# The first x1 tile waits for merged attention weights block by block, and the next low-rank matmuls come one tile later

## The chip, the cores and the metric

The kernel runs on one core of a Trainium2 chip. The metric is the device time of one execution in microseconds, as the median of several.

## What is computed

Cut to what matters; `x` has 2 x 1024 tokens of 512 values, `_dequant` looks 4-bit codes up in a table and scales them by block.

```python
xn = _layernorm(x)
# attention part: linear, so its four weights can be merged into one matrix
q, k, v = (_lin_lora(xn, _dequant(codes_attn[j], scales_attn[j]), lora_A_h[j], lora_B_attn[j]) for j in (0, 1, 2))
attn = (q + k + v) / 3.0
x1 = xn + _lin_lora(attn, _dequant(codes_attn[3], scales_attn[3]), lora_A_h[3], lora_B_attn[3])
g = _lin_lora(x1, _dequant(codes_gu[0], ...), lora_A_h[4], lora_B_gu[0])   # 512 -> 1792
u = _lin_lora(x1, _dequant(codes_gu[1], ...), lora_A_h[5], lora_B_gu[1])
d = _lin_lora(_silu(g) * u, _dequant(codes_down, ...), lora_A_down, lora_B_down)
s = x1 + d
# s is gated by the silu of a two-of-three mixture of experts on xn
out = x + s * _silu(_L0_ffn_ref(xn, ...))
```

## The kernel before

The kernel first normalises and transposes the tokens, then runs the chosen experts, and meanwhile ScalarE and VectorE decode the attention weights. TensorE merges these into one 512 x 512 matrix, C, in four blocks of 128 rows; ScalarE writes the high float16 half of each block and VectorE the low half, into `cpair`. The x1 stage then multiplies C with the normalised tokens: 16 tiles of 128 x 512 in two passes of eight, each tile four blocks of three matmuls (high x high, high x low, low x high), summed in one of four PSUM banks. ScalarE and VectorE split each tile into its two halves in `x1T`, and beside that they decode the weight units 1 and 2 of the gate, up and down matrices (`unit_step`); the low-rank part of a unit (`unit_lora`) is a group of TensorE matmuls whose result VectorE adds. `unit_lora(i + 1, (0, 1))` waits for VectorE's last sum of the unit before, and x1 tile number t waits for VectorE's low half of tile t - 4, whose bank it takes. Once all 16 tiles are split, the stage of `gate_up` and `down` begins, which fills the rest of the kernel.

Of the kernel before, what the change touches and what calls it, by code (L numbers as in the profile page):

```python
# [26 lines left out]
KT = D // P  # L27
# [60 lines left out]
def build(nc, x, attn_codes, attn_scales, attn_scales_o, unit_codes, unit_scales, lora_bt, lora_a,  # L88
# [3 lines left out]
    with ctx:  # L92
# [3 lines left out]
        def sem(name):  # L96
            return ctx.enter_context(nc.semaphore(name))
# [147 lines left out]
        c_ready = sem("c_ready")  # L245
# [80 lines left out]


        tiles_before = [NCH * sum(n for _, n in GROUPS[:g]) for g in range(len(GROUPS))]

        def ring(v, n):  # L330
# [297 lines left out]
        def _(vec):  # L628
            vector = nc.vector

            for e, (_, bias) in enumerate(NF4_TERMS):
                vector.memset(tbias[:, 0, e:e + 1], bias)
                vector.memset(tbias[:, 1, e:e + 1], bias * WS)
# [13 lines left out]
            for w in range(2):  # L647
                vec.sem_inc(w_ready[w], 1)

            arrives = {t: q for q, (t, _) in enumerate(X_LOADS)}  # L650

            def stats(t):
# [336 lines left out]
        def _(pe):  # L989
            mm = nc.tensor.matmul  # L990

            def three(dst, stationary, moving, first, last):

                mm(dst, stationary(0), moving(0), start=first, stop=False)  # L994
                mm(dst, stationary(0), moving(1), start=False, stop=False)  # L995
                return mm(dst, stationary(1), moving(0), start=False, stop=last)  # L996
# [74 lines left out]
            def unit_lora(u, pieces):  # L1071

                for k in pieces:

                    pe.wait_ge(usum, 3 * u + (4 if k == 2 else 3))
                    if k < 2:
                        for i in range(KT):
                            last = mm(ps[:, UBA + k, i * P:(i + 1) * P], s_au[:, k, i * P:(i + 1) * P],  # L1078
                                      s_bu[:, k, col(u * P, P)], start=True, stop=True)
                    else:  # L1080
                        last = mm(ps[:, UBA, :], s_ad[:, col(u * P, P)], s_bd, start=True, stop=True)
                    last.then_inc(uba_ps, 1)
# [13 lines left out]
                mm(ps[:, i, i * P:(i + 1) * P], ident[:, :], ident3[:, :], start=False, stop=True).then_inc(c_ps, 1)  # L1096


            pe.wait_ge(c_ready, KT)
            with pe.Fori(0, 2) as i:  # L1100
                for t in range(8):
                    c, o = t // KT, t % KT
                    pe.wait_ge(x1_ready, 8 * i + t + 1)
                    for k in range(KT):
                        last = three(ps[:, t % 4, :], lambda h: cpair[:, h, k, o * P:(o + 1) * P],
                                     lambda h: xnT[:, h, k, bass.ds(i * (2 * CH) + c * CH, CH)], k == 0, k == KT - 1)
                    last.then_inc(x1_ps, 1)
                    if t == 0:
                        unit_lora(i + 1, (0, 1))
                    if t == 5:  # L1110
                        unit_lora(i + 1, (2,))
# [114 lines left out]
```

## Time and profile before

| | before |
|---|---|
| time, median of 3 (lowest to highest) | 771.13 us (770.07 to 771.2) |
| span of the profiled execution | 767.1 us |
| busy: TensorE / VectorE / ScalarE | 717.6 us (94%) / 536.8 us (70%) / 400.9 us (52%) |
| mean granted TensorE clock | 0.977 |
| chain that ended last, by engine | PE 86%, DVE 6%, DMA 3%, ACT 2% |
| x1 stage | about 265 to 311 us of the span |

The profile and the timed executions are different ones, and the span runs from the first to the last instruction, so it lies a little under the times. PE is TensorE's matmuls, PEld its weight loads, DVE is VectorE, ACT is ScalarE. Positions are microseconds from the start of the span.

### The profile page before, as it was taken

How to read it: one execution, taken by the hardware profiler on the slowest of the kernel's cores; microseconds unless marked ns; L12 is line 12 of the kernel's file. 1: busy time of each engine (PE TensorE's matmuls, PEld its weight loads, DVE VectorE, ACT ScalarE, POOL GpSimd, SP SyncE). 2: the span in 40 equal slices, each digit the busy share in tenths (PEclk: the TensorE clock that was granted, in tenths of full speed). 3: DMA queues.
4: the chain of work that ended last, by engine and by line, in shares of the span. 5: the costliest groups of instructions: out<-in, count | busy, mean ns of one | idle time of the engine just before them, and what ended most of it. 6: DMA issues, size and time to landing. Idle time of an engine off the chain costs nothing.

```text
span 767.1 us, 11654 instructions
## 1 busy us (share of the span) xinstructions
PE 717.6 (94%) x3514; PEld 333.1 (43%) x3514; DVE 536.8 (70%) x907; ACT 400.9 (52%) x649; POOL 10.0 (1%) x11
## 2 busy tenths in 40 slices
PE   3159999999999899999999999999999999999997
PEld 3143444343444344445554444444444444444443
DVE  6489849777497899577678677767767676145757
ACT  3188858377583477547665645535455362122222
POOL 4000000000000000000000000000000000000000
PEclk9559999999999999999999999999999999999999
DMA  9552132151201521111121111111111130023232
GB/s 212 115 195 96 30 98 69 58 219 41 85 0 66 180 72 67 56 56 55 55 82 55 57 55 43 39 56 55 56 50 33 55 137 0 1 111 131 81 117 110
DMA packets 32790, 60.33 MB, mean 79 GB/s; under 512 B 5096, under 2 KB 5480, under 8 KB 32688
## 3 DMA queue, kind: packets, MB, share of 16 engines
q1 hardware_dynamic: 31568, 53.92, 21.9%
q0 software_dynamic: 1184, 5.96, 3.2%
q8 instruction: 16, 0.26, 0.1%
q14 instruction: 22, 0.18, 0.1%
HBM read 51.48 MB, written 8.39 MB: 78 GB/s over the span
## 4 chain that ended last, share of the span: by engine, by line
PE 86%; DVE 6%; DMA 3%; ACT 2%; issue 1%; SPq 1%; DVEq 0%; ACTq 0%
PE ps L994 27%; PE ps L996 27%; PE ps L995 27%; DMA reg_b<-in_x 3%; PE ps L1095 1%; PE ps L1064 1%; PE ps L1138 1%; PE ps L1078 1%; DVE suma L761 1%; DVE reg_a L677 1%; ACT term L475 1%; DVE bst L656 1%; SPq L343 0%; PE ps L1046 0%; PE ps L1047 0%
## 5 line engine op out<-in xcount | busy, mean ns | idle before, releaser
L475 ACT ACTIVATE term<-codes,tbias 128x512 f32<-128x512 int32 x290 | 190.3, 714 | 13.1 <-DMA codes<-in_unit_codes 12.4
L994 PE MATMUL ps<-reg_b,reg_c 128*128 (+1 forms) x448 | 169.8, 379 | 1.6 <-DVE reg_b L907 1.6
L995 PE MATMUL ps<-reg_b,reg_c 128*128 (+1 forms) x448 | 169.8, 379 | 0.0
L996 PE MATMUL ps<-reg_b,reg_c 128*128 (+1 forms) x448 | 169.8, 379 | 0.0
L761 DVE SCALAR_TENSOR_TENSOR suma<-term,suma 128x512 f32<-128x512 f32 x174 | 119.5, 687 | 16.5 <-ACT term L475 14.3
L915 DVE SCALAR_TENSOR_TENSOR reg_d<-ps,reg_d 128x512 f32<-128x512 f32 x56 | 38.6, 690 | 113.2 <-PE ps L996 106.4
L580 ACT ACTIVATE reg_d<-reg_d 128x512 f16<-128x512 f32 x56 | 35.4, 632 | 113.3 <-DVE reg_d L915 113.3
L994 PE MATMUL ps<-reg_c,reg_d 128*128 128x512 f16 x224 | 84.9, 379 | 0.0
L996 PE MATMUL ps<-reg_c,reg_d 128*128 128x512 f16 x224 | 84.9, 379 | 0.0
L995 PE MATMUL ps<-reg_c,reg_d 128*128 128x512 f16 x224 | 84.9, 379 | 0.0
L576 ACT ACTIVATE reg_d<-ps 128x512 f32<-128x512 f32 x56 | 33.3, 595 | 76.2 <-PE ps L996 76.1
L994 PEld LDWEIGHTS ps<-reg_b,reg_c 128*128 128x128 f16 x448 | 43.8, 98 | 54.9 <-DVE reg_b L907 2.1
L996 PEld LDWEIGHTS ps<-reg_b,reg_c 128*128 128x128 f16 x448 | 43.8, 98 | 52.8
L995 PEld LDWEIGHTS ps<-reg_b,reg_c 128*128 128x128 f16 x448 | 43.8, 98 | 52.8
L547 ACT ACTIVATE reg_c<-suma 128x512 f32 (+1 forms) x42 | 26.3, 626 | 58.5 <-DVE suma L884 58.0
L994 PE MATMUL ps<-reg_a,reg_b 128*128 x128 | 49.2, 384 | 0.5 <-ACT reg_d L522 0.5
L995 PE MATMUL ps<-reg_a,reg_b 128*128 x128 | 49.0, 383 | 0.0
L996 PE MATMUL ps<-reg_a,reg_b 128*128 x128 | 49.0, 383 | 0.0
L994 PE MATMUL ps<-reg_b,reg_d 128*128 128x512 f16 x128 | 48.8, 382 | 0.0
L995 PE MATMUL ps<-reg_b,reg_d 128*128 128x512 f16 x128 | 48.5, 379 | 0.0
L996 PE MATMUL ps<-reg_b,reg_d 128*128 128x512 f16 x128 | 48.5, 379 | 0.0
L920 DVE TENSOR_TENSOR reg_d<-reg_d 128x512 f16<-128x512 f32 x56 | 38.5, 687 | 11.1 <-ACT reg_d L580 11.1
(141 smaller groups left out, 895.8 us busy)
## 6 DMA issues: line engine op xcount, KB each, us to landing
codes<-in_unit_codes SPq DMA_DIRECT2D x42, 256.0 KB, 2.7
scl<-in_unit_scales SPq DMA_DIRECT2D x84, 128.0 KB, 2.9
reg_b<-in_w SPq DMA_DIRECT2D x9, 1024.0 KB, 5.1
codes<-in_attn_codes SPq DMA_DIRECT2D x16, 256.0 KB, 2.7
m_store<-reg_c POOLq DMA_DIRECT2D x2, 2048.0 KB, 8.0
reg_e<-m_store SPq DMA_DIRECT2D x12, 256.0 KB, 4.5
reg_e<-in_x SPq DMA_DIRECT2D x12, 256.0 KB, 4.4
out<-reg_e SPq DMA_DIRECT2D x12, 256.0 KB, 2.4
```

Source lines behind the costliest of these rows:

```text
L475: nc.scalar.activation(term[:, e, :], codes_k, ACT.Relu, bias=tbias[:, ws, e:e + 1], scale=NF4_TERMS[e][0] * (WS if ws else 1.0)).then_inc ...
L547: nc.scalar.activation(units[:, col(slot, 1), 0, k * PC:(k + 1) * PC].rearrange("p a n -> p (a n)"), suma[:, k, :], ACT.Copy).then_inc(uhi, 1)
L576: nc.scalar.activation(sgate[:, r, :], ps[:, GATE, :], ACT.Silu, scale=1.0 / WS).then_inc(silu_done, 1)
L580: nc.scalar.activation(hffn[:, r, 0, :], h32[:, r % 2, :], ACT.Copy).then_inc(h_hi, 1)
L656: vector.bn_stats(bst[:, t, :], xs[:, t, :]).then_inc(stats_step, 1)
L677: vector.tensor_tensor(xnT[:, 1, :, t * P:(t + 1) * P], ps[:, t % TBANKS, :].rearrange("p (k t) -> p k t", k=KT), xnT[:, 0, :, t * P:(t + ...
L761: ins = vector.scalar_tensor_tensor(a, term[:, step, :], NF4_CAPS[step - 1] * factor, other, ALU.min, ALU.add)
L915: vector.scalar_tensor_tensor(h32[:, r % 2, :], ps[:, UP, :], 1.0 / WS, sgate[:, r, :], ALU.mult, ALU.mult).then_inc(h_ready32, 1)
L920: vector.tensor_tensor(hffn[:, r, 1, :], h32[:, r % 2, :], hffn[:, r, 0, :], ALU.subtract).then_inc(h_ready, 1)
L994: mm(dst, stationary(0), moving(0), start=first, stop=False)
L995: mm(dst, stationary(0), moving(1), start=False, stop=False)
L996: return mm(dst, stationary(1), moving(0), start=False, stop=last)
```

## The change

The wait for all four blocks of C ahead of the x1 stage goes. In its place the first tile of each pass waits ahead of each block for that block alone. The low-rank matmuls of pieces 0 and 1 of the next unit come behind the second tile of the pass and no longer behind the first.

```diff
-            pe.wait_ge(c_ready, KT)
             with pe.Fori(0, 2) as i:
                 for t in range(8):
                     c, o = t // KT, t % KT
                     pe.wait_ge(x1_ready, 8 * i + t + 1)
                     for k in range(KT):
+                        if t == 0:
+                            pe.wait_ge(c_ready, k + 1)
                         last = three(ps[:, t % 4, :], lambda h: cpair[:, h, k, o * P:(o + 1) * P],
                                      lambda h: xnT[:, h, k, bass.ds(i * (2 * CH) + c * CH, CH)], k == 0, k == KT - 1)
                     last.then_inc(x1_ps, 1)
-                    if t == 0:
+                    if t == 1:
                         unit_lora(i + 1, (0, 1))
                     if t == 5:
                         unit_lora(i + 1, (2,))
```

## Rows read from the trace of the kernel before

**Rows 1.** Timeline of TensorE, 264 to 312 us: start us, us, engine, line, [idle before <-releaser].

```profile
264.98 0.39 PE L994 MATMUL ps<-reg_a,cpair 128*128 x1 [1.71 <-DVE cpair L896]
...
268.84 0.62 PE L1078 MATMUL ps<-stack 128*128 x8 [1.09 <-DVE suma L884]
...
311.48 0.39 PE L994 MATMUL ps<-reg_b,reg_c 128*128 128x512 f16 x1 [1.65 <-DVE reg_b L907]
```

**Rows 2.** Timeline of VectorE in the same stretch.

```profile
285.21 0.68 DVE L761 SCALAR_TENSOR_TENSOR suma<-term,suma 128x512 f32<-128x512 f32 x1
286.11 0.69 DVE L907 SCALAR_TENSOR_TENSOR reg_b<-ps,reg_b 128x512 f32 x1 [0.21 <-ACT reg_b L569]
286.72 0.68 DVE L761 SCALAR_TENSOR_TENSOR suma<-term,suma 128x512 f32<-128x512 f32 x1
...
309.95 0.68 DVE L763 SCALAR_TENSOR_TENSOR suma<-codes,suma 128x512 f32<-128x512 int32 x1
310.73 0.69 DVE L907 SCALAR_TENSOR_TENSOR reg_b<-ps,reg_b 128x512 f32 x1
```

## The prediction

> Around the change TensorE, VectorE and ScalarE hand over to each other, and TensorE is not alone in setting the pace. It idles 1.71 us ahead of the first x1 tile and another 1.09 us ahead of the low-rank matmuls behind it [rows 1]. One x1 tile is twelve matmuls 0.215 us apart, 2.58 us.
>
> With the change the first tile starts behind the merge matmuls, at about 263.3 us instead of 264.98; its first three blocks last 1.9 us, so the fourth is ready when it is wanted. The second tile then fills most of the wait up to 268.84, and TensorE enters the third tile one tile, 2.58 us, earlier. That is the most that the change could give.
>
> I expect most of it to be lost before the stage ends. TensorE leaves the stage only when VectorE has written the last low half, which starts at 310.73 and releases it at 311.48 [rows 1, 2]. VectorE starts operations 0.6 us apart nearly throughout this stage [rows 2], and its work does not shrink; the unit's sum that releases the low-rank matmuls is not moved either. Only where VectorE waits for a tile does it gain: 0.30 us ahead of the one at 286.11 (0.90 us spacing instead of 0.60), 0.18 ahead of the last one (0.78 instead of 0.60) [rows 2]. I take both sizes in both passes as an estimate, 0.96 us at most, less some for waits between VectorE and ScalarE in the same places: 0.8 us. TensorE's final wait of 1.65 us [rows 1] grows instead. Behind the stage TensorE is the limit, so the 0.8 us stays.
>
> The strongest way to end slower: a TensorE that idles less is granted a lower clock for some microseconds behind the stage, or the new per-block waits break the overlap of weight load and matmul, giving about 773 us.
>
> Predicted 770.3 us, range 769.0 to 771.6; faster by over 0.2% 0.13, within 0.2% 0.80, slower by over 0.2% 0.07.

## The result and the profile after

The changed kernel is slower, by a quarter of a per cent.

| | before | after |
|---|---|---|
| time, median (lowest to highest) | 771.11 us (770.05 to 771.92), 12 executions | 772.42 us (770.81 to 774.16), 12 executions |
| ratio after / before, 95% interval | | 1.0023 (1.0014 to 1.0031) |
| profiled execution: time / span | not recorded / 767.1 us | 773.63 us / 772.0 us |
| busy TensorE / VectorE / ScalarE | 717.6 / 536.8 / 400.9 us | 719.7 / 536.3 / 399.7 us |
| mean granted clock, profiled execution | 0.977 | 0.970 |

VectorE and ScalarE are busy as long as before, within 0.5 and 1.2 us. TensorE has the same 3514 matmuls and is busy 2.1 us longer. The page of the changed kernel shows the granted clock at 8 tenths in the slice from 309 to 328 us (the seventeenth digit), where the kernel before has a 9, which stands for 90% or more. (The fourth digit, 58 to 77 us, also fell from 9 to 8; that lies ahead of the change.)

```profile
span 772.0 us, 11656 instructions
...
PE 719.7 (93%) x3514; PEld 333.1 (43%) x3514; DVE 536.3 (69%) x907; ACT 399.7 (52%) x649; POOL 10.0 (1%) x11
...
PEclk9558999999999999899999999999999999999999
```

TensorE's waits in the changed kernel, over the whole span (total us, times, longest us): the wait for `cpair` is gone, the one ahead of the low-rank matmuls (L1078) fell from 1.6 to 0.4 us, and the one for the last x1 tile rose from 1.6 to 3.9 us.

```profile
PE ps L994 <- DVE reg_b L907: 3.9, 1, 3.9
...
PE ps L1078 <- DVE suma L884: 0.4, 1, 0.4
```

TensorE's timeline answers to [rows 1]. The first line is the low-rank group of pass one. The second is the last x1 matmul, the third the first `gate_up` matmul, released 3.86 us after the last x1 matmul ended. The lines behind it stand 0.426 us apart where those of the kernel before stand 0.215 apart, up to 319.38.

```profile
271.67 0.62 PE L1078 MATMUL ps<-stack 128*128 x8 [0.39 <-DVE suma L884]
...
309.20 0.38 PE L996 MATMUL ps<-reg_a,cpair 128*128 x1
313.44 0.61 PE L994 MATMUL ps<-reg_b,reg_c 128*128 128x512 f16 x1 [3.86 <-DVE reg_b L907]
313.85 0.63 PE L995 MATMUL ps<-reg_b,reg_c 128*128 128x512 f16 x1
314.27 0.63 PE L996 MATMUL ps<-reg_b,reg_c 128*128 128x512 f16 x1
...
318.54 0.63 PE L994 MATMUL ps<-reg_b,reg_c 128*128 128x512 f16 x1
318.96 0.58 PE L995 MATMUL ps<-reg_b,reg_c 128*128 128x512 f16 x1
319.38 0.38 PE L996 MATMUL ps<-reg_b,reg_c 128*128 128x512 f16 x1
319.60 0.38 PE L994 MATMUL ps<-reg_b,reg_c 128*128 128x512 f16 x1
```

The same stretch by windows of the changed kernel (length, busy time of the engines, then PEclk, the DMA share and GB/s). The clock is at 1.00 in all windows from 264 to 309 us. It falls at about 312.5 us, when TensorE has been idle for 3.0 us, and returns at about 319.4 us: 6.8 us at 0.50, of which TensorE works 5.9 us.

```profile
core 0: us, PE busy (x) PEld busy (x) DVE busy (x) ACT busy (x) POOL busy (x), PEclk, DMA share, GB/s
300.00:309.00 9.00, 9.00 (x44) 4.03 (x43) 8.97 (x16) 7.03 (x13) 0.00 (x0) 1.00 0.19 58
309.60:312.60 3.00, 0.00 (x0) 0.00 (x0) 3.00 (x6) 1.11 (x2) 0.00 (x0) 0.99 0.43 122
312.60:313.40 0.80, 0.00 (x0) 0.00 (x0) 0.80 (x3) 0.00 (x0) 0.00 (x0) 0.50 0.64 164
313.40:319.00 5.60, 5.56 (x14) 1.99 (x15) 1.97 (x3) 0.80 (x2) 0.00 (x0) 0.50 0.33 98
319.00:321.50 2.50, 2.50 (x12) 1.10 (x11) 0.00 (x0) 1.71 (x2) 0.00 (x0) 0.93 0.00 0
321.50:330.00 8.50, 8.50 (x64) 4.82 (x63) 3.66 (x6) 4.80 (x8) 0.00 (x0) 1.00 0.01 2
```

VectorE's timeline answers to [rows 2]. The spacings of 0.90 and 0.78 us are now 0.60 and 0.61, and the stage's last low half starts at 312.71.

```profile
266.77 0.69 DVE L896 SCALAR_TENSOR_TENSOR cpair<-ps,cpair 128x512 f16<-128x512 f32 x1 [1.17 <-ACT cpair L560]
...
288.04 0.68 DVE L761 SCALAR_TENSOR_TENSOR suma<-term,suma 128x512 f32<-128x512 f32 x1
288.64 0.68 DVE L907 SCALAR_TENSOR_TENSOR reg_b<-ps,reg_b 128x512 f32 x1
...
312.10 0.68 DVE L763 SCALAR_TENSOR_TENSOR suma<-codes,suma 128x512 f32<-128x512 int32 x1
312.71 0.68 DVE L907 SCALAR_TENSOR_TENSOR reg_b<-ps,reg_b 128x512 f32 x1
...
321.74 0.69 DVE L915 SCALAR_TENSOR_TENSOR reg_d<-ps,reg_d 128x512 f32<-128x512 f32 x1 [5.41 <-PE ps L996]
```

Positions of two executions can't be subtracted as they stand, since everything ahead of the change ended at another time. So the span is cut at three VectorE operations that both kernels have: the last low half of C, the last low half of x1, and the first hidden tile (L915). The kernel before has them at 263.94, 310.73 and 316.87 us.

| us | before | after | difference |
|---|---|---|---|
| start to last low half of C (code not touched) | 263.94 | 266.77 | +2.83 |
| to last low half of x1 | 46.79 | 45.94 | -0.85 |
| to first hidden tile | 6.14 | 9.03 | +2.89 |
| to the end | 450.23 | 450.26 | +0.03 |

The first line lies ahead of every changed instruction and varies from one execution to another (see below). What the change did is -0.85 + 2.89 = +2.04 us.

### The profile page after: what moved, and what is told of

Read it like the earlier page. It is cut to its first block, busy times and chain, and to the rows that moved or that the text cites. A ratio compares the mean times of both kernels' runs of the same rounds, so it can differ in the third digit from the quotient of the medians.

```text
span 772.0 us, 11656 instructions
## 1 busy us (share of the span) xinstructions
PE 719.7 (93%) x3514; PEld 333.1 (43%) x3514; DVE 536.3 (69%) x907; ACT 399.7 (52%) x649; POOL 10.0 (1%) x11
## 4 chain that ended last, share of the span: by engine, by line
PE 86%; DVE 5%; DMA 3%; ACT 2%; issue 1%; SPq 1%; DVEq 0%; ACTq 0%
PE ps L994 27%; PE ps L995 27%; PE ps L996 27%; DMA reg_b<-in_x 3%; PE ps L1095 1%; PE ps L1064 1%; PE ps L1139 1%; ACT term L475 1%; PE ps L1078 1%; DVE reg_a L677 1%; DVE suma L761 1%; DVE bst L656 1%; SPq L343 0%; PE ps L1046 0%; PE ps L1047 0%
## 5 line engine op out<-in xcount | busy, mean ns | idle before, releaser
L915 DVE SCALAR_TENSOR_TENSOR reg_d<-ps,reg_d 128x512 f32<-128x512 f32 x56 | 38.6, 689 | 116.3 <-PE ps L996 109.4
```

The lines of the kernel that those rows point to most:

```text
L915: vector.scalar_tensor_tensor(h32[:, r % 2, :], ps[:, UP, :], 1.0 / WS, sgate[:, r, :], ALU.mult, ALU.mult).then_inc(h_ready32, 1)
```

## The experiments

The theory: the x1 stage does end 0.85 us earlier, but TensorE is now idle for 3.86 us ahead of `gate_up`, the granted clock falls to half in that gap, and coming back costs 2.9 us. The rivals: the per-block waits, or moving the low-rank matmuls, cost time by themselves. The four kernels were timed on one chip beside the kernel before, whose median there was 770.78 us over 27 executions; the changed kernel itself was not timed again there, so its 1.0023 is that of the result above. The kernels of the experiments had 11, 10, 10 and 4 executions, in the order below, and each has one trace.

### The gap filled with matmuls of no use

```diff
+            for n in range(9):
+                mm(ps[:, 4, :], cpair[:, 0, n % KT, 0:P], xnT[:, 0, n % KT, 0:CH], start=True, stop=True)
             pe.wait_ge(x1_ready, 4 + 16)
             gate_up(0, 0, 0)
```

> The changed kernel, plus nine 128x512 matmuls of no use into an idle bank, placed between the last x1 tile and TensorE's final wait of the x1 stage; at 0.215 us apart they fill about 1.9 of the 3.86 us in which TensorE stood idle there. They add work and remove none. Theory (the long idle gap lets the granted clock fall to 0.5 just behind it, which costs 2.9 us, and the stage itself ends about 0.85 us earlier than before): the clock stays at 1.00 behind the gap, no matmul of the next stage lies 0.425 us from its neighbour, and the time is about 0.8 us below the kernel before, ratio 0.999, some 2 us below the changed kernel. Rival (the clock is innocent; the per-block waits, or something earlier in the kernel, cost the time): still about 1.0023, as the changed kernel, or more, since work was added.

Measured: 770.26 us (769.46 to 772.68), ratio 0.9997 (0.9986 to 1.0008). The interval holds the expected 0.999 and lies apart from the 1.0014 to 1.0031 of the changed kernel: 2.0 us (0.26%) came back by adding work. It also holds 1, so the times alone do not show the 0.8 us below the kernel before that were expected. TensorE's timeline of this kernel, across the gap, with the last filler matmuls first:

```profile
309.80 1.03 PE L1166 MATMUL ps<-reg_a,cpair 128*128 128x512 f16 x4
312.75 0.39 PE L994 MATMUL ps<-reg_b,reg_c 128*128 128x512 f16 x1 [1.92 <-DVE reg_b L907]
312.97 0.38 PE L995 MATMUL ps<-reg_b,reg_c 128*128 128x512 f16 x1
313.19 0.38 PE L996 MATMUL ps<-reg_b,reg_c 128*128 128x512 f16 x1
```

The gap is 1.92 us, and the matmuls behind it stand 0.215 us apart at once. The stage took 45.93 us and the way to the first hidden tile 6.13 us, so 0.87 us less than before in all. The theory holds, the rival does not.

A busy DMA does not slow the matmuls by itself either: in the kernel before (first line) the DMA engines had a share of 0.75 while the matmuls stood 0.215 us apart at a clock of 1.00, and in the changed kernel (second line) a share of 0.76 in the stretch at 0.50.

```profile
314.00:315.00 1.00, 1.00 (x7) 0.45 (x5) 0.37 (x1) 0.67 (x1) 0.00 (x0) 1.00 0.75 229
316.00:317.00 1.00, 1.00 (x4) 0.44 (x3) 0.33 (x1) 0.00 (x0) 0.00 (x0) 0.50 0.76 252
```

### Only the wait split by block

```diff
-                    if t == 1:
+                    if t == 0:
                         unit_lora(i + 1, (0, 1))
```

(against the changed kernel)

> Only the wait is split by block; the low-rank matmuls stay behind the first tile. Theory: the first tile starts 1.7 us earlier, and TensorE then idles about 3.0 us instead of 1.09 ahead of the low-rank matmuls, which start where they did; from there on everything is as before and the final gap of the x1 stage stays near 1.65 us. If a gap of 3.0 us is enough to let the clock fall, the half-clock stretch now lies behind that gap, inside the x1 stage, where part of its 2.9 us is hidden by TensorE's slack, and the time is 1 to 1.5 us above before (ratio 1.0015 to 1.002); if not, it is the time of before within 0.3 us. Rival (the per-block waits themselves cost): about 1.0023 without any half-clock stretch in the x1 stage or behind it.

Measured: 772.56 us (769.63 to 773.65), ratio 1.0015 (1.0004 to 1.0026). The gap ahead of the low-rank matmuls is 2.98 us, and the half clock lies behind it, inside the x1 stage. TensorE's timeline of this kernel, and two of its windows:

```profile
268.17 0.38 PE L996 MATMUL ps<-reg_a,cpair 128*128 x1
271.52 0.91 PE L1078 MATMUL ps<-stack 128*128 x8 [2.98 <-DVE suma L884]
272.23 0.63 PE L994 MATMUL ps<-reg_a,cpair 128*128 x1
272.65 0.63 PE L995 MATMUL ps<-reg_a,cpair 128*128 x1
...
274.79 0.54 PE L994 MATMUL ps<-reg_a,cpair 128*128 x1
275.17 0.38 PE L995 MATMUL ps<-reg_a,cpair 128*128 x1
...
270.00:273.00 3.00, 1.48 (x10) 1.00 (x11) 2.21 (x4) 1.60 (x3) 0.00 (x0) 0.78 0.10 19
273.00:276.00 3.00, 3.00 (x10) 1.12 (x9) 2.58 (x4) 2.57 (x5) 0.00 (x0) 0.65 0.48 164
```

The stage took 48.47 us instead of 46.79 (+1.68), and everything behind it what it took before (6.14 us to the first hidden tile). So the split alone gains nothing, since the low-rank matmuls still wait for the same sum, and it costs by the clock. What was expected of the price did not come: the clock fell only just after the low-rank matmuls had started, at 271.70 us, and stood at 0.50 for 3.4 us ((0.22 + 0.35) x 3 / 0.5 by the two windows) and not for 6.8, and nothing of it was hidden: half of 3.4 us is the 1.7 us by which the stage became longer.

What the per-block waits cost by themselves was not isolated in a time; that they cost nothing large is shown by the filled kernel, which has them too, and by the trace of the changed kernel, where the twelve matmuls of the first tile, which hold these waits, stand 0.215 us apart (265.94 to 268.31 us).

### Only the low-rank matmuls moved

```diff
-                    if t == 0:
+                    if t == 1:
                         unit_lora(i + 1, (0, 1))
```

(against the kernel before)

> Only the low-rank matmuls are moved one tile later; the wait for all four blocks stays. Theory: the waits of 1.09 and 0.48 us ahead of the low-rank matmuls go, TensorE is 1.3 to 1.7 us ahead, VectorE ends the stage about 0.8 us earlier, and the final gap of TensorE is about 2.5 us instead of 1.65. If that gap is too short to let the clock fall: ratio 0.999 (0.8 us faster than before), clock 1.00 throughout the stretch; if it is long enough: 1.0027, with 6 us at 0.50 behind the gap. Rival (moving the low-rank matmuls costs by itself): slower without the clock.

Measured: 771.51 us, but from 768.89 to 774.06, ratio 1.0005 (0.9989 to 1.0021): not told from no difference. The gap is 2.69 us. In the profiled execution the clock fell just after TensorE had resumed, at 312.75 us, and stood at 0.50 for 3.4 us, half as long as in the changed kernel. TensorE's timeline of this kernel, and two of its windows:

```profile
312.57 0.47 PE L994 MATMUL ps<-reg_b,reg_c 128*128 128x512 f16 x1 [2.69 <-DVE reg_b L907]
312.83 0.63 PE L995 MATMUL ps<-reg_b,reg_c 128*128 128x512 f16 x1
...
315.82 0.56 PE L996 MATMUL ps<-reg_b,reg_c 128*128 128x512 f16 x1
316.21 0.38 PE L994 MATMUL ps<-reg_b,reg_c 128*128 128x512 f16 x1
...
312.00:315.00 3.00, 2.43 (x7) 0.91 (x8) 2.04 (x4) 0.63 (x1) 0.00 (x0) 0.63 0.08 29
315.00:318.00 3.00, 3.00 (x13) 1.27 (x12) 0.46 (x1) 0.89 (x1) 0.00 (x0) 0.81 0.59 173
```

The stage took 45.92 us (-0.87), the way to the first hidden tile 7.82 us (+1.68): +0.81 us. This half of the change alone gives the whole gain of the stage. Neither of the two expected cases came about in full. The fastest executions (768.89 and 769.07 us) had a mean granted clock of 0.976 and 0.973, the slowest two (774.04 and 774.06 us) 0.969 and 0.971, which would fit a clock that falls in some executions and not in others; with one trace that stays open.

### The kernel before with a longer gap

```diff
             pe.wait_ge(x1_ready, 4 + 16)
+            pe.wait_ge(uready, 3 * 3)
             gate_up(0, 0, 0)
```

> The kernel before with nothing moved, but TensorE's final wait of the x1 stage also waits for the last low half of unit 2, which VectorE writes at 313.68 us: the gap grows from 1.65 us to about 4.6 us with no other difference. Theory: two costs, 3.0 us for the later start, and 2.9 us more since the clock falls to 0.50 behind the gap: 5.9 us in all, ratio 1.0076. Rival (the clock has no part, or does not follow the gap): 3.0 us, ratio 1.0039, and the clock at 1.00 behind the gap.

Measured: 775.85 us (775.5 to 777.25), ratio 1.0067 (1.0051 to 1.0082). The expected 1.0076 lies inside, the rival's 1.0039 outside. TensorE's timeline of this kernel (the profile names no releaser for the wait; VectorE's write that it was given to wait for runs from 315.00 to 315.69 us):

```profile
310.78 0.38 PE L996 MATMUL ps<-reg_a,cpair 128*128 x1
315.80 0.58 PE L994 MATMUL ps<-reg_b,reg_c 128*128 128x512 f16 x1 [4.64 <-issue]
316.17 0.63 PE L995 MATMUL ps<-reg_b,reg_c 128*128 128x512 f16 x1
...
321.29 0.56 PE L995 MATMUL ps<-reg_b,reg_c 128*128 128x512 f16 x1
321.69 0.38 PE L996 MATMUL ps<-reg_b,reg_c 128*128 128x512 f16 x1
```

The stage took 46.79 us, exactly as before, and the way to the first hidden tile 11.99 instead of 6.14: +5.85 us. Of these 2.99 are the later start (315.80 - 312.06 = 3.74 us behind the last low half, instead of 0.75) and 2.86 are the half clock. A gap alone, with nothing of the change in the kernel, costs what it costs in the changed kernel.

## Why the prediction was wrong

**Main cause.** In the stage in which the change lies (the x1 stage: 16 tiles of merged weights times tokens, each of which VectorE must split before the next stage may start) TensorE ran ahead, then stood idle for 3.86 us instead of 1.65 ahead of the next stage, and in that gap its granted clock fell from 1.00 to 0.50 (2.4 to 1.2 GHz). It stayed there for 6.8 us, 5.9 of them with TensorE at work. The first fourteen matmul steps of the next stage (`gate_up`) took 5.94 us (313.44 to 319.38) instead of 14 x 0.2155 = 3.02 us. Nothing hides that, for the next stage is bound by TensorE, which in the kernel before is busy for all of the 88 us from 312 to 400 us; behind the first tile that VectorE multiplies there, both kernels take the same time to the end (450.23 and 450.26 us). The cost is 2.9 us against a gain of 0.85 us, +2.04 us in the traces, within the measured +0.23% (0.14 to 0.31%, or 1.1 to 2.4 us).

**The gain: right.** It was forecast that TensorE would be a whole tile (2.58 us) earlier, but that VectorE, which starts an operation every 0.6 us nearly throughout the x1 stage, would let only 0.8 us of it through, where VectorE had stood waiting for a tile. The stage became 0.85 us shorter in the trace. The two spacings that were to close, 0.90 and 0.78 us, closed to 0.60 and 0.61. By the end of the first pass of eight tiles 0.48 us had been gained, the sum of the two sizes; the second pass gave 0.37, a little less than the same again.

**The growing wait: seen, and priced at nothing.** "TensorE's final wait of 1.65 us grows instead" is the step that failed. Its two parts make 3.86 us: 1.65 - 0.85 for the stage that ends earlier, and about 3.1 for TensorE that is done earlier, by one tile and the 0.48 us that it no longer waits in the second pass. Idle time of TensorE was taken as free since VectorE set the end of the stage, so this term of the sum stood at nothing; it measured 2.9 us. A lower clock was named as a way to end slower, at about 773 us and within a chance of 0.07, but for the opposite reason, that TensorE would idle less. TensorE did idle less in sum: 0.39 + 3.86 = 4.25 us around and in the stage, against 1.71 + 1.09 + 0.48 + 1.65 = 4.93 before. The clock stayed at 1.00 where it was busier and fell where its idle time had come together in one piece, so that the measured 772.42 us lies near 773 does not bear that reason out. With nine matmuls of no use in the gap, which cut it to 1.92 us, the same kernel kept its clock and took 0.9997 of the time before (0.9986 to 1.0008) instead of 1.0023. With nothing of the change made, but the gap lengthened to 4.64 us by a later wait, the start was 2.99 us later and the clock cost 2.86 us more.

The Trainium skill ("TensorE: Matmul & The Clock Gate", section "HAM oscillation — how this bites in real kernels") describes a matmul kernel in which the wait between groups of matmuls, there for DMA, puts the array back to half rate, so that the next group starts cold. This trace agrees in kind: idle, then 0.50, then 1.00 again after 5.9 us of work.

**All executions, not only the profiled one.** The mean granted clock of the changed kernel was 0.971 over its 12 executions (0.969 to 0.973). The 12 executions of the kernel before that were timed with it have no recorded clock; in the later session it was 0.974 over 27 of the kernel before (0.972 to 0.976) and 0.975 over 11 of the kernel with the nine added matmuls. A stretch of 6.8 us at half clock in 772 us is worth 0.004.

**The other causes that were possible: the per-block waits and the moved low-rank matmuls cost nothing large.** The kernel with the nine added matmuls has both and took no longer than the kernel before. With only the wait split, the low-rank matmuls still waited for the same VectorE sum, the gap ahead of them grew from 1.09 to 2.98 us, the clock fell there for 3.4 us, inside the x1 stage, which became 1.68 us longer, and the kernel took 1.0015 (1.0004 to 1.0026) of the time. With only the low-rank matmuls moved, the stage had the whole gain (-0.87 us), the final gap was 2.69 us, the clock fell for 3.4 us (1.68 us lost in the one trace), and the time could not be told from that of before (1.0005, 0.9989 to 1.0021).

**The part ahead of the change.** VectorE's last write of the merged weights, the last low half of C, up to which nothing that was changed holds VectorE up, came at 263.94 us in the profiled execution before and at 266.77 after; in the four other profiled executions it came between 265.27 and 266.63. The 2.8 us between before and after are already there when an early wait of TensorE for VectorE ends (12.12 us long and over at 31.27 us before, 16.91 long and over at 34.08 after), some 230 us ahead of the change, so the largest difference between the two spans is not owed to it. Why that wait ends later stays open. The rest of the kernel behind the first hidden tile (VectorE's first product of the next stage) took between 450.16 and 450.26 us in all six.

## What to carry to other kernels

TensorE idle time off the critical path was not free here, since the work behind it is bound by TensorE: before moving its work earlier, add up how long the gap becomes in which it waits for the engine that really sets the end. Where work runs ahead into one long wait, leave the wait spread over several places, as the kernel before had it (4.93 us in four pieces of at most 1.71, clock at 1.00), or put useful matmuls into it; matmuls of no use did it here. Compare two traces between marks that both kernels have, not by their spans.

## What the runs showed of the hardware

In and behind the x1 stage the clock did not fall in gaps of 1.65 us (two traces), 1.70 to 1.71 us (three) and 1.92 us (one). It fell at gaps of 2.69, 2.98, 3.86 and 4.64 us, each seen in one trace, when TensorE had been idle for 3.0 us (gap of 3.86) and 3.7 us (gap of 4.64), and just after it had resumed in the other two. These lengths are no threshold: near the start of the kernel, around 51 to 58 us, each of the six traces has a gap of 3.3 to 3.7 us in which the clock fell too, in the kernel before when TensorE had been idle for only 1.5 us.

The price was not fixed: 3.4 us at half clock and 1.68 us lost at the gaps of 2.69 and 2.98 us, 6.8 us at half clock and 2.9 us lost at those of 3.86 and 4.64 us. At the lower level 128x512 matmuls start 0.426 us apart, at the upper level 0.215.
